# Attention's layer norm, turns and copies moved chunk by chunk into the memory's read-out, with the inverse root by GpSimd's power

**Profile.** The page is one execution under the profiler, slowest core; times in us unless marked ns, Lnnn a source line. Parts: engine busy times, 40 slices in busy tenths (PEclk is TensorE's granted clock), DMA queues, the critical chain, the costliest instruction groups (busy, mean ns, idle before and its releaser), DMA issues. The chain is left out here.

```text
span 1068.3 us, 24161 instructions
## 1 busy us (share of the span) xinstructions
PE 771.5 (72%) x7837; PEld 476.8 (45%) x7837; DVE 725.1 (68%) x1814; ACT 642.1 (60%) x1446; POOL 574.3 (54%) x743
## 2 busy tenths in 40 slices
PE   2857888888888888888888699453744406888860
PEld 2444445454444545454444244200634305777750
DVE  2584788888888888888888524797565533666656
ACT  2655788888888788878888121384313404766750
POOL 0045677777777777777777492100065462555550
PEclk9886999999999999999999799776555557999995
DMA  9009999993000000000000320300011112222217
GB/s 214 1 3 189 135 185 134 24 5 1 0 0 0 0 0 0 0 0 0 0 0 1 82 79 0 86 13 0 1 40 36 34 44 58 72 76 76 71 48 239
DMA packets 107900, 51.97 MB, mean 49 GB/s; under 512 B 42560, under 2 KB 100696, under 8 KB 107856
## 3 DMA queue, kind: packets, MB, share of 16 engines
q1 hardware_dynamic: 101472, 41.24, 29.3%
q0 software_dynamic: 4544, 9.38, 2.7%
q10 hardware_dynamic: 1840, 0.79, 0.4%
HBM read 19.40 MB, written 29.44 MB: 46 GB/s over the span
## 5 line engine op out<-in xcount | busy, mean ns | idle before, releaser
L534 DVE SCALAR_TENSOR_TENSOR l_m<-l_m,l_eta,lp_g 128x256 f32<-128x256 f32 x512 | 219.6, 476 | 40.4 <-PE lp_g L646 26.0
L383 POOL TENSOR_TENSOR s_w<-l_kw,l_m 128x512 f32<-128x512 f32 x192 | 238.5, 1278 | 12.1 <-DVE l_m L534 12.1
L480 ACT ACTIVATE l_kw<-s_w,l_keep_lr 128x256 f32<-128x256 f32 x384 | 171.2, 506 | 0.0
L1344 POOL DMA_INDIRECT f_yg<-f_yr,f_xmeta x78 | 74.9, 960 | 82.6 <-DVE f_yr L1639 70.4
L1339 POOL DMA_INDIRECT f_xg<-f_xrow,f_place x64 | 62.7, 979 | 74.4 <-DVE f_place L1570 56.1
L1630 DVE TENSOR_TENSOR f_hs_lo<-f_hh,f_hs_hi 128x512 bf16<-128x512 f32 x78 | 50.5, 689 | 56.8 <-ACT f_hs_hi L1325 56.8
L1319 ACT ACTIVATE f_hh<-fp_v,f_bcol 128x256 f32<-128x256 f32 x156 | 61.1, 475 | 40.3 <-PE fp_v L1438 37.5
L473 ACT COPY l_wt<-lp_b 128x512 f32<-128x512 f32 x96 | 56.4, 588 | 29.0 <-PE lp_b L639 29.0
L388 POOL TENSOR_TENSOR l_kw<-s_w,l_keep 128x512 f32<-128x512 f32 x64 | 65.2, 1039 | 0.0
L639 PE MATMUL lp_b<-s_cst,s_w 128*128 128x128 f32 x384 | 63.1, 288 | 2.2 <-ACT s_w L521 1.3
L639 PEld LDWEIGHTS lp_b<-s_cst,s_w 128*128 128x128 f32 x384 | 44.0, 144 | 33.0 <-ACT l_wt L473 13.9
(11 more groups left out here) (311 smaller groups left out, 1945.9 us busy)
## 6 DMA issues: line engine op xcount, KB each, us to landing
f_xg<-s_pad SPq DMA_DIRECT2D x1, 17280.0 KB, 122.8
f_xt<-f_xg SPq DMA_DIRECT2D x39, 130.0 KB
r_w<-in_L_ffn_W_dram SPq DMA_DIRECT2D x16, 256.0 KB, 4.0
s_w<-f_yg SPq DMA_DIRECT2D x16, 256.0 KB, 3.7
xs<-in_x_dram SPq DMA_DIRECT2D x8, 256.0 KB, 7.6
out_dram<-s_x SPq DMA_DIRECT2D x8, 256.0 KB, 3.1
s_xsh<-t_xl SPq DMA_DIRECT2D x4, 448.0 KB, 3.5
f_yg<-f_yr,f_xmeta POOLq DMA_INDIRECT x78
```

The source lines that it names most:

```text
L383: nc.gpsimd.tensor_tensor(W[k][:, half(h), :], KW[k][:, half(h), :], M[k][:, half(h), :], ALU.add).then_inc(w_ready[k], 1)
L480: m = nc.scalar.mul(KW[k][:, b, :], W[k][:, b, :], keep_lr[:, b:b + 1])
L534: i = nc.vector.scalar_tensor_tensor(out=M[k][:, b, :], in0=M[k][:, b, :], scalar=eta[:, b:b + 1], in1=ps_g[b][:, 0:256], op0=ALU.mult, op ...
L1344: nc.gpsimd.indirect_dma_start(sb["yg"][:, :], bass.IndirectOffsetOnAxis(ap=xmeta[:, j, a, 0:1].bitcast(mybir.dt.int32), axis=0), yr[j % R ...
```

**Timings so far.**

| | before |
|---|---|
| time, median of 3 runs | 1067.51 us (1066.05 to 1070.42) |
| the profiled execution's own time | 1070.09 us |
| its span in the profile | 1068.3 us |
| busy: TensorE, VectorE, ScalarE, GpSimd | 771.5, 725.1, 642.1, 574.3 us |
| mean granted TensorE clock | 0.874 of full speed |
| the reading of the memory | 594.5 to 677.2 us of the span |

**Computes.**

```python
def reference(x, ...):
    x = x + _L0_conv_ref(_gn(x), ...)     # a memory, trained in 32 steps, then read by every token:
                                          #   h = q;  for w1, w2 in mean_params: h = h + gelu(h @ w1) @ w2
    t = _to_tokens(x)                     # 4 sequences of 1024 tokens of 128 features
    t = t + _L1_attn_ref(_ln_t(t), ...)   # additive attention over a band of 32 keys
    t = t + _L1_ffn_ref(_ln_t(t), ...)    # 8 experts, 2 for each token
    return _from_tokens(t, x)

def _ln_t(v, eps=1e-05):
    m = jnp.mean(v, axis=-1, keepdims=True)
    s = jnp.var(v, axis=-1, keepdims=True)
    return (v - m) / jnp.sqrt(s + eps)

def _L1_attn_ref(x, Wt, Wx, bh, Wa, ba):
    q = jnp.einsum('btf,fu->btu', x, Wt)[:, :, None, :]
    k = jnp.einsum('bsf,fu->bsu', x, Wx)[:, None, :, :]
    h = jnp.tanh(q + k + bh)
    ...
```

**Change tried.** The norm of attention goes into the reading of the memory. GpSimd adds epsilon to the four variances of a chunk and raises the sum to the power -0.5, VectorE subtracts the mean and multiplies in round n+6 for chunk n, TensorE turns the four tiles at the end of the same round into the bank of `ps_h`, and ScalarE copies them to `xlf`. The product into `ps_h` waits for that copy from round 7 on. The root, the reciprocal, the norms, turns and copies at the head of `attend` are taken out, and the buffer `xl` is allocated outside both blocks.

```diff
 # read_out
+        ve, mhalf = buf("ve", [128, NT]), buf("mhalf", [128, 4])
+        ps_t = ps_h
...
             def _(pool):
...
+                nc.gpsimd.memset(mhalf[:, :], -0.5).then_inc(rstd_ready, 1)
+                for n in range(N):
+                    pool.wait_ge(mv_ready, n + 1)
+                    nc.gpsimd.tensor_scalar(ve[:, 4 * n:4 * n + 4], sb["mv"][:, 4 * n:4 * n + 4, 1], 1e-5, None, ALU.add).then_inc(rstd_ready, 1)
+                    pool.wait_ge(rstd_ready, 2 * n + 2)
+                    nc.gpsimd.tensor_tensor(rstd[:, 4 * n:4 * n + 4], ve[:, 4 * n:4 * n + 4], mhalf[:, :], ALU.pow).then_inc(rstd_ready, 1)
...
             def _(act):
-                for k in range(N + 2):
+                for k in range(N + 6):
...
+                    if 6 <= k:
+                        n = k - 6
+                        act.wait_ge(xl_turned, n + 1)
+                        nc.scalar.copy(xlf[:, 512 * n:512 * n + 512], ps_t[:, :]).then_inc(xlf_ready, 1)
...
             def _(pe):
-                for k in range(N + 4):
+                for k in range(N + 6):
...
                         if n >= 1:
                             pe.wait_ge(h_ready, n)
+                        if k >= 7:
+                            pe.wait_ge(xlf_ready, k - 6)
...
+                    if 6 <= k:
+                        n = k - 6
+                        pe.wait_ge(xl_ready, 4 * n + 4)
+                        pe.wait_ge(h_ready, min(k, N))
+                        if n >= 1:
+                            pe.wait_ge(xlf_ready, n)
+                        for i in range(4):
+                            m = nc.tensor.transpose(ps_t[:, 128 * i:128 * i + 128], xl[:, 4 * n + i, :], ident)
+                        m.then_inc(xl_turned, 1)
...
             def _(dve):
+                def normed(n):
+                    dve.wait_ge(rstd_ready, 2 * n + 3)
+                    for t in range(4 * n, 4 * n + 4):
+                        nc.vector.tensor_scalar(xl[:, t, :], sb["x1"][:, t, :], sb["mv"][:, t, 0:1], rstd[:, t:t + 1],
+                                                ALU.subtract, ALU.mult).then_inc(xl_ready, 1)
...
-                for k in range(1, N + 5):
+                for k in range(1, N + 6):
...
                             m = nc.vector.bn_aggr(sb["mv"][:, 4 * n + i, :], bst[:, 4 * n + i, :])
                         m.then_inc(mv_ready, 1)
+                    if 6 <= k:
+                        normed(k - 6)

 # attend
             def _(act):
-                act.wait_ge(ve, 1)
-                nc.scalar.activation(std[:, :], std[:, :], ACT.Sqrt).then_inc(std_ready, 1)
-                for g in range(NT // 4):
-                    act.wait_ge(xl_turned, g + 1)
-                    nc.scalar.copy(xlf[:, 512 * g:512 * g + 512], ps[g % 2][:, :]).then_inc(xlf_ready, 1)
...
             def _(pe):
-                for g in range(NT // 4):
-                    pe.wait_ge(xl_ready, 4 * g + 4)
-                    if g >= 2:
-                        pe.wait_ge(xlf_ready, g - 1)
-                    for i in range(4):
-                        m = nc.tensor.transpose(ps[g % 2][:, 128 * i:128 * i + 128], xl[:, 4 * g + i, :], ident)
-                    m.then_inc(xl_turned, 1)
...
             def _(dve):
-                mv = sb["mv"]
-                nc.vector.tensor_scalar(std[:, :], mv[:, :, 1], 1e-5, None, ALU.add).then_inc(ve, 1)
-                dve.wait_ge(std_ready, 1)
-                nc.vector.reciprocal(rstd[:, :], std[:, :]).then_inc(rstd_ready, 1)
-                dve.wait_ge(rstd_ready, 1)
-                for n in range(NT):
-                    nc.vector.tensor_scalar(xl[:, n, :], sb["x1"][:, n, :], mv[:, n, 0:1], rstd[:, n:n + 1],
-                                            ALU.subtract, ALU.mult).then_inc(xl_ready, 1)
```

More of the change, by code:

```diff
@@ L746, in read_out @@
         z = [buf(f"z{i}", [128, 512]) for i in range(2)]
-        bst = buf("bst", [128, NT, 6])
+        bst, rstd, xl = buf("bst", [128, NT, 6]), buf("rstd", [128, NT]), sb["xl"]
+        ve, mhalf = buf("ve", [128, NT]), buf("mhalf", [128, 4])
+        xlf = sb["qf"][:, :, :, :].rearrange("p b t c -> p (b t c)")
+        rstd_ready, xl_ready, xl_turned, xlf_ready = (sb[n] for n in ("rstd_ready", "xl_ready", "xl_turned", "xlf_ready"))
         w1g = [buf(f"w1g{i}", [128, H]) for i in range(2)]
@@ L827, in _ @@
                         nc.scalar.activation(g0[k % 2][:, :], ps_a0[:, :], ACT.Gelu_apprx_tanh).then_inc(g0_ready, 1)
-                    if k >= 2:
+                    if 2 <= k <= N + 1:
                         n = k - 2
@@ L882, in _ @@
                         i.then_inc(z_done, 1)
-                    if 4 <= k:
+                    if 4 <= k <= N + 3:
                         n = k - 4
@@ L918, in bias @@
                     return nc.vector.scalar_tensor_tensor(out=sb["btab"][0:NSPLIT, 0:H + 128], in0=bs[2][:, :], scalar=part(2), in1=bs[0][:, :], op0=ALU.mult, op1=ALU.add)
-                for k in range(1, N + 5):
-                    if k >= N + 1:
+                for k in range(1, N + 6):
+                    if N + 1 <= k <= N + 4:
                         for i in range(2 * (k - N - 1), 2 * (k - N - 1) + 2):
@@ L945, in _ @@
                         nc.vector.tensor_tensor(x1, ps_x[:, :], x1, ALU.add).then_inc(x1_ready, 1)
-                    if 5 <= k:
+                    if 5 <= k <= N + 4:
                         n = k - 5
@@ L971, in buf @@
             return ctx.enter_context(nc.sbuf_tensor("t_" + name, shape, F32))
-        xl = buf("xl", [128, NT, 128])
+        xl, xl_ready, xlf_ready = sb["xl"], sb["xl_ready"], sb["xlf_ready"]
         xlf = sb["qf"][:, :, :, :].rearrange("p b t c -> p (b t c)")
@@ L983, in attend @@
         mx = buf("mx", [128, NTB * B])
-        std, rstd = buf("std", [128, NT]), buf("rstd", [128, NT])
         sb["e"] = e
@@ L993, in attend @@
         es_ready, et_done = sem("t_es"), sem("t_et")
-        ve, std_ready, rstd_ready, xl_ready = sem("t_ve"), sem("t_std"), sem("t_rstd"), sem("t_xl")
-        xl_turned, xlf_ready = sem("t_turn"), sem("t_xlf")
         qk_done, qk_ready = sem("t_qk"), sem("t_qkr")
@@ L1691, in build @@
         alloc("xtail", [128, S // 128, 128], stack=mem)
+        rows = mem.enter_context(ExitStack())
+        alloc("xl", [128, NT, 128], stack=rows)
+        for name in ("rstd_ready", "xl_ready", "xl_turned", "xlf_ready"):
+            sb[name] = st.enter_context(nc.semaphore(name))
         read_out(nc, st, sb, inp)
         attend(nc, st, sb, inp)
+        rows.close()
         experts(nc, st, sb, inp, out)
```

**Effect.** Change in run time: +2.2%.

The changed kernel takes 1091.59 us (median; 1087.89 to 1095.54) beside 1067.77 us (1066.01 to 1071.83) for the kernel before in the same comparison: 2.2% slower, ratio 1.0221, 95% interval 1.0199 to 1.0242. One of the nine executions of the changed kernel took 2355.1 us, for a cause that is not known; range and ratio leave it out, and without it the median is 1091.2. The profiled execution took 1091.62 us.

What follows compares the result with a forecast made beforehand. In the reading, in-order TensorE without slack was to bind first, VectorE towards the end: about 23.5 us added. Less about 5.7 us saved in attention, net plus 17.8, giving 1085.3 us, range 1078 to 1093.

Steps and rivals of the forecast that it cites:

- the waits of rounds 6 to 8: Reading, rounds 6 to 8: TensorE loses 4.1 us per round waiting for norms, 12.4 in all, plus 1.0 for ScalarE's copy.
- ScalarE's copy out of the shared bank: Reading, the round without a new first product: the shared bank adds some 1.0 us for this copy.
- the rounds behind them: End of the reading, where VectorE binds: 5.5 us for five chunks' norms, about 3 of waits, 1.6 for last turn and copy.
- In-order wait: Reading: the new turn needs norms made in the same round, so TensorE waits, losing 4.1 us in each of three rounds.
- Attention's saving: Head of attention: without root, norms, turns and copies, projections wait only for loads; about 5.7 us saved, perhaps less.
- late norms: End of the reading, VectorE busy for 9.48 of 10 us: the norms of the other five chunks add 5.5 us.
- The last turn and copy: End of the reading: the last chunk's turn on TensorE and copy add 1.6 us.
- the late waits: Towards the reading's end: about 3 us of waits in which VectorE now stands behind turns.
- The way in which it would not have been slower: No early TensorE waits, half the late norms in VectorE's idle time: about 4 us added, 5.7 saved, 1065.5 us.

Runs made afterwards that it cites:

- the norms alone: Changed kernel with turns and copies back at the head of attention, norms and GpSimd's power still in the reading: 1066.09 us, ratio 1.0041 to the kernel before.

**Why the prediction was right in direction and about 6 us short.**

The main cause: the new turn of a chunk stands in TensorE's program at the end of the very round in which VectorE makes that chunk's norms, so TensorE, which works in order, stands still in each round until they are there. It stood idle for 21.4 us in this way, and fell to its lower clock behind several of these waits (granted 0.50 in round 8, between 659.1 and 662.6 us). With the turns fed from the raw rows, the rows ahead of their norm, which were ready two rounds earlier, and all work left in place, the reading of the memory took 91.6 us in place of 113.1 (82.9 before the change), and the kernel 5.9 us more than before in place of 23.8. With turn and copy one round later and the whole computation done, the reading took 92.7 us and the kernel 8.7 us more than before.

The forecast had two parts in the reading: 13.4 us for the waits of rounds 6 to 8 (three of 4.1, and 1.0 for ScalarE's copy out of the shared bank), and 10.1 us for the rounds behind them. The turns of the chunks to token rows, which stand ahead of the new ones in each round, mark these two stretches in every profile: from the start of the turn of chunk 2 to that of chunk 5 (18.79 us before the change), and from there to the end of the reading (12.31 us before the change). The turn of chunk 5 before the change and after it, where that of chunk 2 starts at 646.38 and 641.39:

```profile
665.17 0.60 PE L889 MATMUL rp_x<-s_cst,r_z 128*128 128x128 f32 x4
```

```profile
679.83 0.60 PE L905 MATMUL rp_x<-s_cst,r_z 128*128 128x128 f32 x4
```

| added to the kernel before, us | rounds of the three waits | rounds behind them |
|---|---|---|
| forecast | 13.4 | 10.1 |
| the change (two profiles) | 19.65, 19.62 | 10.05, 10.05 |
| the change, waits filled with turns of a constant (two profiles) | 14.08, 14.09 | 9.17, 8.97 |
| the change, turn and copy one round later | 1.88 | 7.89 |
| the norms alone | 0.00 | 6.26 |

What these rows lack of the whole reading, 0.0 to 0.6 us, lies ahead of the first wait.

- **In-order wait, forecast as the main cost: right.** The forecast was 4.1 us lost in each of rounds 6 to 8, from the aggregation's end plus four norms, a signal and a turn. In round 6 the next chunk's product moved from 0.44 to 4.64 us behind the previous turn's start, 4.2 later, with a wait of 3.14 us that VectorE's norms ended. That the sum fits to 0.1 is partly luck: the new turn began 0.2 us earlier than forecast and, at the lower clock, held TensorE 0.3 us longer. The aggregation from which the forecast counted is that of chunk 1, not of chunk 2, which leaves the sum as it is. The Trainium skill (PSUM — Partial Sum Buffer, section Engine vs sequencer instructions) says that matmuls start and complete in program order. The trace agrees: the product behind the turn started only at 646.03, although its place before the change shows that it needed nothing from the turn. TensorE waited so in four more rounds too (3.13, 3.14, 2.98 and 2.76 us). The norms for their part are late by their place at the end of VectorE's round: in round 7 the inverse root was there at 645.51 and the norms began at 656.53. Whether norms at the start of VectorE's round would shorten the wait as well, no run shows.
- **The price of the waits of rounds 6 to 8, forecast at 13.4 us: measured 19.65; this is the step that failed.** The sum priced the waits and the added work and let the products behind the waits run at their old durations. After the wait of round 6 a product held TensorE for 2.75 us in place of 1.72, in round 8 two took 3.55 and 3.07. With the waits kept but filled with 16 turns of a constant each, these rounds added 14.1 us, close to the forecast, and the whole reading took 106.2 us in place of 113.1; on one chip the filled kernel took 1087.9 us and the changed one 1094.5, with intervals that just overlap. So the clock is worth some 6.5 to 6.9 us of the reading, which were no term of the sum for it, and the reading grew by 30.2 us in place of 23.5. The mean granted clock alone would mislead here: in the reading's second half it was 0.74 with the change against 0.92 before and 0.93 with the filled waits, but also only 0.83 with the turns fed from the raw rows, where the reading took 91.6 us. There it was 1.00 from 641 to 668 us and 0.50 to 0.54 behind that, where TensorE had little left to do: what counts is where in the stage the clock falls. The Trainium skill (TensorE: Matmul & The Clock Gate, section HAM oscillation — how this bites in real kernels) describes a kernel in which every wait sends TensorE back to its lower clock, so that each pass starts slow. The trace agrees in part: the product behind the wait of round 6 was slow, while the turn behind an equal wait in round 7 ran at about full clock (0.66 us for four).
- **Attention's saving, forecast at 5.7 us, perhaps less at a lower clock: measured 4.2 until VectorE's first sum and 3.2 over the block.** The projections started earlier than forecast, 5.34 us into the block where they had started at 12.18, a gain of 6.8 (the forecast's own rows give at least 5.5: 689.66 less 684.20). But from their start to VectorE's first sum 7.00 us passed in place of 4.32: the turns that used to run ahead of them had gone, TensorE had been idle for 6.22 us, and eight projections took 1.93 us in place of 1.07. With the turns put back ahead of them, the same projections took 1.07 us again, and attention's block was as short (65.4 us). The forecast named this cost and did not price it.
- **The rounds behind the three waits, forecast at 10.1 us: measured 10.05, in part by luck.** Of the terms, 5.5 us for late norms was somewhat low: the norms alone, with GpSimd's power, added 6.3 there, and the power held VectorE up once, for 0.46 us. The last turn and copy cost 2.1 in place of 1.6: from VectorE's last instruction to the end of the block 2.33 us pass, 0.27 before the change. That leaves about 1.7 for the late waits, forecast at 3, an estimate by difference.
- **The way in which it would not have been slower, 1065.5 us without early waits: its condition did not hold.** It wanted half of the late norms to find idle time on VectorE, and they found none: the norms alone added 6.3 us there, more than the 5.5 that they take. Without the waits, with raw rows turned, the kernel still took 5.9 us more than before. The sum itself, 4 added and 5.7 saved, gives 1065.8.
- **The time.** 1091.6 us against 1085.3 forecast lies within the range of 1078 to 1093, near its top. By stages of the two profiles the change costs 27.0 us (30.2 less 3.2), by the medians 23.8. The training ahead of it, which is not touched, was 5.5 us shorter in the profile of the changed kernel; the profiled execution before was 2.3 us above its median, and the other 3.2 are not settled by these runs.

So, with the parts taken away one after another, the added 27.0 us are: 6.9 for norms (6.3 of it in VectorE's full rounds), 1.8 for turns and copies, about 14.6 to 15 for TensorE's waits, 6.5 to 6.9 for its lower clock behind them, less 3.2 in attention. The waits cost less than the 21.4 us for which TensorE stood idle, as it had idle time in the last rounds before the change too (busy for 4.79 of 10 us). Most of the cost is the order: with turn and copy one round later, the kernel took 8.7 us more than before in place of 23.8.

**What to carry to other kernels.**

When a consumer is streamed into a software pipeline, place it by the round in which its input is finished, not by the round in which it is made: in an engine that works in order, a wait at the end of a round delays all that is ready behind it. Price a wait of TensorE twice, as the wait and as the lower clock of the products behind it; here the second was nearly half of the first (6.5 to 6.9 us beside some 15). Work that leaves the head of a stage gains only if the engine that takes it on has room: VectorE was busy for 95% of the last rounds, and the norms alone made the reading 6.9 us longer, where attention gave back 3.2.

**What the runs showed of the hardware that was not expected.**

- Waits of the same length did not cost the same: behind 3.14 us of idle TensorE four turns took 1.11 us in round 6 and 0.66 in round 7; behind those of round 7 it was the product after a further wait of 0.77 us that was slow (3.75 us). A second profile of the changed kernel shows the same.
- Work that changes no result gave time back: with 96 turns of a constant in the waits, 11.5 us of TensorE's time, the reading was 6.5 to 6.9 us shorter in two pairs of profiles. The kernel's median was 6.6 us lower on one chip, with intervals that just overlap.
- GpSimd's power of a tile of 128x4 took 1.03 us, its addition on the same tile 0.23.
